# A short GpSimd fill behind every row scatter of a graph layer and expert layer

**Profile.** The page is one execution under the profiler, slowest core; times in us unless marked ns, Lnnn a source line. Parts: engine busy times, 40 slices in busy tenths (PEclk is TensorE's granted clock), DMA queues, the critical chain, the costliest instruction groups (busy, mean ns, idle before and its releaser), DMA issues.

```text
span 774.6 us, 13831 instructions
## 1 busy us (share of the span) xinstructions
PE 629.4 (81%) x4209; PEld 563.3 (73%) x4209; DVE 458.3 (59%) x1409; ACT 362.7 (47%) x852; POOL 383.1 (49%) x477
## 2 busy tenths in 40 slices
PE   2879988788778897898887749989889998988970
PEld 1667867677666776676677649979889988888860
DVE  2638887578676875776556524445445444444457
ACT  3366665555647455556355323434443344343430
POOL 4313656476366563763565614445445454454462
PEclk9989999899899898999999759999999999999995
DMA  7962223432133124321440255545444544454499
GB/s 250 310 237 109 66 95 113 138 130 69 76 137 138 62 75 137 137 87 50 137 144 22 88 208 170 181 157 197 159 160 165 186 152 153 160 180 152 165 357 304
DMA packets 59888, 116.50 MB, mean 150 GB/s; under 512 B 8527, under 2 KB 35200, under 8 KB 59816
## 3 DMA queue, kind: packets, MB, share of 16 engines
q1 hardware_dynamic: 50200, 97.61, 36.9%
q0 software_dynamic: 8896, 17.00, 6.4%
q10 hardware_dynamic: 720, 1.01, 0.4%
HBM read 61.80 MB, written 25.63 MB: 113 GB/s over the span
## 4 chain that ended last, share of the span: by engine, by line
PE 56%; DVE 16%; issue 15%; another core or an unknown queue 5%; ACT 4%; SPq 2%; DMA 1%; POOL 1%; ACTq 0%; DVEq 0%; POOLq 0%
PE ps_g L708 9%; PE ps_y L708 8%; PE ps_agg L496 5%; PE ps_h L496 5%; PE ps_t L503 5%; DVE adjT_lo L1070 5%; PE ps_agg L498 5%; PE ps_agg L497 5%; PE ps_h L498 4%; PE ps_h L497 4%; PE ps_t L685 2%; ACT adjT_hi L744 2%; DVE hn L1116 2%; DVE st L1046 2%
## 5 line engine op out<-in xcount | busy, mean ns | idle before, releaser
L1029 POOL DMA_INDIRECT parts<-adj_in,goes x150 | 147.5, 983 | 164.0 <-ACT adj_in L887 109.9
L962 POOL DMA_INDIRECT slots<-rows,dest x128 | 126.2, 986 | 42.7 <-issue 37.7
L1070 DVE TENSOR_TENSOR adjT_lo<-ps_t,adjT_hi 128x512 fp32r<-128x512 f32 x128 | 88.2, 689 | 53.3 <-ACT adjT_hi L744 43.9
L744 ACT ACTIVATE adjT_hi<-ps_t 128x512 fp32r<-128x512 f32 x128 | 76.1, 595 | 91.4 <-PE ps_t L503 79.9
L887 ACT ACTIVATE adj_in<-adj_in,share 128x128 f32<-128x128 f32 x150 | 49.4, 392 | 142.3 <-issue 122.3
L503 PE MATMUL ps_t<-ident,adj_in 128*128 128x128 f32 x512 | 81.3, 284 | 17.4 <-POOL adj_in L948 17.4
L503 PEld LDWEIGHTS ps_t<-ident,adj_in 128*128 128x128 f32 x512 | 67.6, 148 | 36.1 <-issue 15.2
L556 PE MATMUL ps_y<-W2s,siluT 128*128 128x128 f32 x512 | 67.9, 283 | 12.6 <-issue 12.0
L496 PE MATMUL ps_agg<-adjT_hi,xn_hi 128*128 128x512 f32 (+1 forms) x152 | 70.6, 465 | 7.8 <-DVE adjT_lo L1070 7.7
L708 PE MATMUL ps_y<-W2e,hb 128*128 x600 | 72.0, 276 | 4.0 <-issue 3.7
L708 PE MATMUL ps_g<-W2e,hn 128*128 x600 | 72.2, 276 | 2.4 <-issue 1.1
(11 more groups left out here) (214 smaller groups left out, 1355.5 us busy)
## 6 DMA issues: line engine op xcount, KB each, us to landing
adj_in<-in_adj SPq DMA_DIRECT2D x16, 2048.0 KB
W1cur<-W1e SPq DMA_DIRECT2D x26, 512.0 KB
adj_in<-slots SPq DMA_DIRECT2D x50, 196.5 KB
xn_hi<-W1e SPq DMA_DIRECT2D x12, 512.0 KB
xn_lo<-W1e SPq DMA_DIRECT2D x12, 512.0 KB
W1e<-parts SPq DMA_DIRECT2D x8, 512.0 KB, 13.6
out<-x_all SPq DMA_DIRECT2D x8, 512.0 KB, 5.6
adj_in<-biases SPq DMA_DIRECT2D x50, 66.0 KB
```

The source lines that it names most:

```text
L744: act.activation(adjT_hi[m % 2][:, :], ps_t[m % 2][:, :], ACT.Copy).then_inc(s_hi, 1)
L962: pool.indirect_dma_start(out=slots, out_offset=bass.IndirectOffsetOnAxis(ap=dest[q % 2][:, c, j:j + 1], axis=0), in_=rows[q % 2][:, c, j, ...
L1029: pool.indirect_dma_start(out=parts, out_offset=bass.IndirectOffsetOnAxis(ap=goes[u % 8][:, j:j + 1], axis=0), in_=ye[ku][:, j, :], in_off ...
L1070: dve.tensor_tensor(adjT_lo[m % 2][:, :], ps_t[m % 2][:, :], adjT_hi[m % 2][:, :].bitcast(FP32), ALU.subtract).then_inc(s_lo, 1)
```

**Starting point.**

- time before, median of 3 (lowest, highest): 783.11 us (782.95, 784.24)
- the profiled execution: 776.38 us, span 774.6 us
- busy: PE, PEld: 629.4 us (81%), 563.3 us (73%)
- busy: DVE, ACT, POOL: 458.3 us (59%), 362.7 us (47%), 383.1 us (49%)
- chain that ended last: PE 56%, DVE 16%, issue 15%, ACT 4%, POOL 1%
- POOL's two scatters: 128 in the first part, 126.2 us; 150 in the second, 147.5 us

**Task.**

```python
# x: (8, 1024, 128), adj: (8, 1024, 1024), hidden width 512, 8 experts, 2 of them per token
def gnn(x, adjacency, epsilon, W1, b1, rms_weight, W2, b2):
    agg = epsilon * x + einsum('bnm,bmd->bnd', adjacency, x)
    h = silu(rmsnorm(einsum('bnd,dh->bnh', agg, W1) + b1, rms_weight))
    return einsum('bnh,hd->bnd', h, W2) + b2

def ffn(x, Wg, bg, W1, b1, W2, b2):
    topk_scores, topk_idx = top_k(einsum('bsd,ed->bse', x, Wg) + bg, 2)
    combine = sum(softmax(topk_scores)[..., None] * one_hot(topk_idx, 8), axis=-2)
    out = 0
    for e in range(8):
        h = relu(einsum('bsd,hd->bsh', x, W1[e]) + b1[e])
        out = out + combine[..., e:e + 1] * (einsum('bsh,dh->bsd', h, W2[e]) + b2[e])
    return out

x = x + gnn(layernorm(x), adj, ...)
x = x + ffn(layernorm(x), ...)
```

**Modification.** A scratch tile of 128x128 floats is added that nothing reads. Behind each of the 128 scatters of the first part GpSimd fills it with zeros and then waits for this fill. Behind each of the 150 scatters of the second part it first waits for the fill ahead of it, and then issues its own fill without waiting for it.

```diff
+        pause = sb("rest_of_pool", [P, P])
...
+        s_rest = sem("pool_rest_over")
...
                         bounds_check=E * R - 1, oob_is_err=True).then_inc(s_scat[q % 2], 16)
+                    pool.memset(pause[:, :], 0.0).then_inc(s_rest, 1)
+                    pool.wait_ge(s_rest, 2 * GT * q + GT * c + j + 1)
...
+            first_rests = 2 * GT * NG
+
             def scatter_results(t, k):
...
                             in_=ye[ku][:, j, :], in_offset=None, bounds_check=2 * TOK - 1,
                             oob_is_err=False).then_inc(s_ysc[ku], 16)
+                        wait(pool, s_rest, first_rests + J * u + j)
+                        pool.memset(pause[:, :], 0.0).then_inc(s_rest, 1)
```

**Outcome.** Faster: a run takes 2.9% less time than it did.

The changed kernel took 763.91 us (median of 10 runs, 755.80 to 772.64), the kernel before 783.67 us over ten runs (779.73 to 790.50). The ratio is 0.9711, 95% interval 0.9663 to 0.9760: about 3% faster. Ratios and their intervals leave out slow runs, those more than 1.5% above the fastest of their kernel; the medians keep them, and by the two medians above the ratio would be 0.9748. The profiled execution took 766.18 us with a span of 764.4 us, against 776.38 and 774.6 us before, so the two traces show about half of the difference of the medians.

The account below looks back on a forecast made before the run. The prediction took PE to bound the kernel, with DVE behind it in the first part. Its terms summed to 0, with 0.3 us for small shifts, giving 783.4 us, range 781.9 to 787.0.

Parts of the forecast that it names:

- the change adds work to POOL alone and removes nothing: Whole kernel: it hangs on PE, POOL is 1% of the chain that ended last; added POOL work relieves nothing.
- The size of a fill with its wait: Between scatters: 1.53 to 1.73 us apart, 0.26 to 0.46 more for each, 2.1 to 3.7 us for a group's eight.
- The norm factors that the others wait for were to come when they came before: First part: POOL's idle time absorbs the fills, so factors for PE, ACT and DVE come no later.
- The two idle times of POOL that were to take up the delay: First part, even steps: 2.23 us behind the eighth scatter, 1.57 before the next norm factor, together 3.80.
- My way to slower: Fill with wait costs 0.6 us or more, or writes delay DVE: 789 us; slower by over 0.2% had chance 0.23.
- The fills were to fit into the second part: Second part: three fills add about 0.6 to 1.2 us to a tile, fitting in POOL's 110 us waiting for ACT.

**Why the prediction was wrong.**

I forecast no change, 783.4 us with 781.9 to 787.0; the kernel became 3% faster (ratio 0.9711, 0.9663 to 0.9760).

- **The step that failed: the change adds work to POOL alone and removes nothing.** I put the relief at nothing without a reason, and it is the main cause of the gain. Between the eight scatters of a group in the first part, which stood 1.28 us apart, the fill and its wait put a distance: 2.00 us. While the scatters were dense, the word that PE had finished reached DVE late. DVE stood idle for 43.1 us in all ahead of the addition that needs PE's rank product (which counts the tokens ahead of each for its expert); in the changed kernel it is 2.1 us. In one step the product ended at 273.39 and DVE started at 275.55; with the scatters apart it starts at once, though PE and DVE stand to each other as before. PE too stopped in the middle of its second layer, 20 times and for 12.0 us in all; after the change not at all. Up to the first load of the second part PE was busy as long as before (358.6 and 358.9 us), and idle for 72.1 us instead of 91.3. With the fills in the first part alone the ratio was 0.9736, and the wait ahead of the ranks 2.0 us. With the same GpSimd time in one piece behind the eight scatters, which stayed dense, it was 0.9950 and 35.1 us.
- **It is the distance, not the fill or its wait.** A fill of one element with the wait (scatters 1.87 us apart) gave 0.9592; a long fill without a wait for it (1.85 us apart) gave 0.9735. The wait ahead of the ranks was 1.1 and 0.5 us.
- **The size of a fill with its wait.** I estimated 0.26 to 0.46 us for each scatter and it was 0.72, since the scatter behind a wait starts after 0.80 us and not after the 0.16 that I took from one behind an ordinary instruction. That makes 5.8 us for a group's eight instead of 2.1 to 3.7.
- **The norm factors that the others wait for were to come when they came before.** Wrong by that size. The two idle times of POOL that were to take up the delay, 3.80 us together, were used up, and DVE waits 26.1 us for POOL's factor (1.4 before). My way to slower named this, at 0.6 us or more for a fill with its wait, and its condition came true; it was outweighed. 41.0 us less ahead of the ranks, 3.4 less ahead of the addition to x and 24.7 more for the factor make 19.7 us; SP's first load of a tile's rows came 18.8 us earlier (449.90 to 431.06).
- **The fills were to fit into the second part.** Nearly. Scatters there went from 1.28 to 1.36 us apart and brought no relief. With fills there alone the kernel measured 1.3% slower (0.7 to 1.9%, three runs), where I had reckoned 0; in the whole change that isn't resolved.
- **What I could have seen.** The list of waits before the change has "DVE place L1139 <- remote: 43.1, 13, 4.8" among its first ten: 43.1 us in 13 waits ahead of the ranks, with no releaser. I took a wait without a releaser as something fixed. Each of them began between the fifth and the eighth scatter of a train.

The Trainium skill, "Perfetto Trace Analysis", in its summary of the profiler window per engine type, says that for TensorE the reported end is an estimate and that the spreading of the semaphore update is hidden. In this case's trace the product shows an end at 273.39, DVE went on 2.16 us later, and no row stands for what lies between.

Open: what the dense scatters clog. The runs show that their distance decides, but none separates their descriptors, their data and their completion updates. Since the span and the clock of every run were recorded, none shows either whether the recording takes part in it.

The gains of the experiments aren't the worth of the distance alone, since PE's granted clock differed too. With the fill of 128x128 and no wait for it, scatters 1.37 us apart, 35.9 us of waits for late word from PE were still there, and the ratio was 0.9689, no worse than with the full distance. Against the kernel with the long fill, PE was idle for 14.7 us more up to the first load of the second part, but at a clock of 0.97 instead of 0.92 the same instructions kept it busy for 21.0 us less. In the change itself the clock did not help: it was 0.92 there, and 0.93 before. Why the clock differs between these kernels is open.

**What to carry to other kernels.**

When an engine waits for a product that is long done, and the profile names no releaser, look at what else runs at that moment; here it was GpSimd issuing indirect DMAs back to back. Work added to an engine off the path isn't only a cost: ask whether it spreads out something that holds the others up, and try the smallest distance that does. The fill of one element had the best ratio (0.9592), but half of its lead over the full fill in the first part was PE's clock, so compare busy time for the same instructions before you credit a change with the whole of a gain. Total busy time and the chain by engine told the wrong story: POOL grew from 1% to 20% of the chain in a faster kernel.

**What the runs showed of the hardware.**

- A scatter of 128 rows costs GpSimd 0.97 us. The next follows after 0.30 us alone, after 0.17 behind a fill, and after 0.80 behind a wait for a fill.
- Trains of such scatters 1.28 us apart come with late news of PE at DVE and ACT, 0.6 to 5.9 us at a time (ahead of the ranks 2.0 to 4.8), and with stops of PE itself of up to 1.2 us. At 1.85 to 2.00 us apart no wait without a releaser was left ahead of the ranks or of the addition to x; at 1.37 there were 35.9 us of them, one of 7.3. In the second part, with three scatters to a tile 1.28 to 1.36 us apart, such waits stayed in every run.
- For the same 2259 instructions of the first part PE was busy for 342.4 us at a granted clock of 0.97 and for 363.4 at 0.92, in two kernels that differ in GpSimd's fills alone.
- A fill of 128x704 floats took 706 ns, one of 128x128 204 to 230, one of a single element 91.
